# Third layer of a four-layer graph network: the row of score maxima is turned by one transposition and spread by a multiply, in place of eight transpositions and a copy

## The chip, the cores and the metric

One core of a Trainium2 chip runs the whole kernel. The metric is the device time of one execution in microseconds (us); lower is better. TensorE is called PE here, VectorE DVE, ScalarE ACT, GpSimd POOL and SyncE SP, as in the profile.

## The reference

Eight graphs (batches) of 1024 nodes with 128 features pass through four layers, each of which adds its result to x. The third layer, which the change touches, is attention with eight heads of 16 features over the 1024 nodes, then two layer norms and a small feed-forward part:

```python
qkv = jnp.einsum('fnc,ck->fnk', x, w_qkv)
...
scores = jnp.einsum('fnhd,fmhd->fhnm', q, k) / jnp.sqrt(jnp.asarray(D, x.dtype))
mask = (adj > 0)[None, None, :, :]
scores = jnp.where(mask, scores, jnp.asarray(-1000000000.0, x.dtype))
attn = jax.nn.softmax(scores, axis=-1)
t = jnp.einsum('fhnm,fmhd->fnhd', attn, v).reshape(F, N, C)
```

The softmax runs over the neighbours m of a node n, so each node of each head needs the maximum of its masked scores (1024 maxima a head).

## The kernel before

The kernel is written by hand: every engine has its own instruction list, in program order, and semaphores with fixed counts join them. A loop goes over the eight batches; a batch is one layer after the other, and within the loop nothing of the third layer overlaps with another layer except the loading of inputs.

In the third layer the scores of a head are made twice, as products of bfloat16 parts of q and k that are stacked to 96 rows (`K2 = 96`, six terms of 16 features) in `stq` and `stk`, two views of the tensor `arena`.

- **Natural scores** (`natural_scores(k)` on PE, L1448; for the first head L1451): a block of 128 nodes n by 512 neighbours in one of two PSUM banks. DVE's `row_max(k)` (L1050, after a tiny memset at L329) adds the mask and takes the minimum of the negated scores; the second half of a block writes the node's result as a bfloat16 column of `mneg`. A head has 16 such steps (8 blocks, two halves) and so 8 columns of 128 maxima. PE may write block k when `row_max(k-2)` is done (`nat_used`); DVE waits for `nat_ps`.
- **The turn of the maxima**: `max_row(h)` on PE (L1469) transposes the eight columns, one at a time, into row 96 of a PSUM bank, 1024 bfloat16 values side by side; `row_out(h)` on DVE (L1058) copies that one row into row 96 of `stq`.
- **Transposed scores** (`scores2(n, half)`, L1481, and a mask product L1484 for the tiles that are masked here): 128 neighbours by 512 nodes, with 97 rows: row 96 of `stk` holds ones, so that each node's maximum is subtracted in the same product. n counts eight tiles a head, 64 in all. The first tile of a head waits for `row_out` of that head (`mrow_ready`).
- ACT takes the exponential (L661), POOL masks five tiles of eight afterwards (L500), and `values2` on PE (L1501, eight products for two tiles) multiplies with the values. `context_out` on DVE (L1063) takes a head's result out of PSUM.

The order is written out by hand. Natural scores run more than a head ahead of the transposed ones: four a pair of tiles, one in the even step and three in the odd step. `max_row(h + 1)` stands on PE in step 5 of each head, after the third natural product of that step and ahead of `values2`; on DVE `row_out(h + 1)` stands at the same step, after the three `row_max` of that step and ahead of the `row_max` of the next:

```python
if jt == 5 and h + 1 < H1:
    row_out(h + 1)
```

Only for head 0 is it otherwise: `max_row(0)` and `row_out(0)` stand after natural product 17, ahead of the first transposed scores. SP issues the copies that fill the stacks of heads 0 and 2 to 7 and the row of ones (L399); ACT issues those of head 1.

Of the kernel before, what the change touches and what calls it, by code (L numbers as in the profile page):

```python
# [19 lines left out]
BF16 = mybir.dt.bfloat16  # L20
I32 = mybir.dt.int32
ALU = mybir.AluOpType
# [3 lines left out]
P = 128  # L26
NT = 8
N = P * NT
# [3 lines left out]
H1, DH1 = 8, 16  # L32
# [6 lines left out]

TERMS2 = [(0, 0), (0, 1), (1, 0), (0, 2), (2, 0), (1, 1)]  # L40
K2 = len(TERMS2) * DH1
SINK = 40.0
LEAD = 8

# [12 lines left out]
def made_by(kind, n):  # L57

    return MAKER1[:n].count(kind)
# [40 lines left out]
def program(nc, x, adj, w, out, B):  # L100
    with ExitStack() as ctx:
        def sb(name, shape, dt=F32):
            return ctx.enter_context(nc.sbuf_tensor(name, shape, dt))
# [7 lines left out]
        ps = ctx.enter_context(nc.psum_tensor("ps", [P, 8, HALF], F32))  # L111
# [3 lines left out]
        ident_b = sb("ident_b", [P, P], BF16)  # L115
        neg_ident_b = sb("neg_ident_b", [P, P], BF16)
        ones = sb("ones", [P, H1 * (DH1 + 1)])
        ones_b = sb("ones_b", [1, N], BF16)
        tick = sb("tick", [1, 4])
        act_tick = sb("act_tick", [1, 2])  # L120
        pick = sb("pick", [P, 2, DH0])
# [54 lines left out]
        mneg = sb("mneg", [P, 2, NT], BF16)  # L176
        junk = sb("junk", [P, 3, HALF], BF16)
        bias3 = sb("bias3", [P, 3])
        cols = sb("cols", [P, 3])
# [10 lines left out]
        stq = arena[:, 0, :].bitcast(BF16).rearrange("p (h n) -> p h n", n=N)  # L190
        stk = arena[:, 1, :].bitcast(BF16).rearrange("p (h n) -> p h n", n=N)
# [103 lines left out]
        mrow_ps = signal("mrow_ps", H1)  # L295
        mrow_ready = signal("mrow_ready", H1)
        ones_row = signal("ones_row", 16)
# [70 lines left out]
        @block.sync  # L368
        def _(sp):
            for dst, src in LOADS:  # L370
                loaded.by(sp.dma_start(dst, src), 16)
            sp.wait_ge(set_pool.sem, 14)
            x_landed.by(sp.dma_start(xin[:, :, :], x_v[0]), 16)

            def batch(b, last):

                if not last:
                    sp.wait_ge(x_freed.sem, x_freed.at(b, 2))
                    x_landed.by(sp.dma_start(xin[:, :, :], x_v[b + 1]), 16)


                sp.wait_ge(gam8_ready.sem, gam8_ready.at(b, 1))
                for h in range(1, H1):
                    if h >= 5:
                        sp.wait_ge(over1.sem, over1.at(b, 2 * made_by("G", 4 * (h - 3))))
                    gam_in[h % 4].by(sp.dma_start(
                        gam[:, h % 4, :], gamp[h:P:H1, :].unsqueeze(1).broadcast_to([P // H1, H1, N])), 16)

                sp.wait_ge(part_h.sem, part_h.at(b, 4))
                for part in range(3):  # L390
                    if part == 1:
                        sp.wait_ge(mid_ready.sem, mid_ready.at(b, 2))
                    elif part == 2:
                        sp.wait_ge(parts_ready.sem, parts_ready.at(b, 2))
                    for t, pair in enumerate(TERMS2):
                        for side in range(2):
                            if pair[side] == part:
                                copy_stack(sp, 0, t, DH1, side, part, 0, 0)
                ones_row.by(sp.dma_start(stk[K2:K2 + 1, :, :],  # L399
                                         ones_b[0:1, :].unsqueeze(1).broadcast_to([1, H1, N])), 16)  # L400
                for h in range(2, H1):
                    for t, pair in enumerate(TERMS2):
                        for side in range(2):
                            copy_stack(sp, h, t, DH1, side, pair[side], h * DH1, h)
                sp.wait_ge(x_done.sem, x_done.at(b, 1))
                x_stored.by(sp.dma_start(out_v[b], xr[:, :, :]), 16)

            if B > 1:
                with sp.Fori(0, B - 1) as b:
                    batch(b, False)  # L410
            batch(B - 1, True)
            sp.wait_ge(x_stored.sem, x_stored.at(B, 0))

# [288 lines left out]
        def _(ve):  # L702
# [56 lines left out]
            seq(ve.tensor_scalar(cols[:, 0:1], bcol[:, 3:4], SHIFT, None, ALU.add))  # L759
            seq(ve.memset(bias3[:, 2:3], -SINK))  # L760
            seq(ve.tensor_scalar(brow[:, BE2, :], brow[:, BE2, :], -1.0, None, ALU.add))
# [39 lines left out]
            def batch(b, last):  # L801
# [154 lines left out]
                for u in range(2 * NT):  # L956
                    c, half = u // 2, u % 2
# [4 lines left out]
                    for pair in range(2):  # L962
                        n = 2 * u + pair
# [49 lines left out]
                for k, n in enumerate(VEC_AT):  # L1013
                    h = n // 4
# [12 lines left out]
                    for odd in range(2):  # L1027
                        jt = 2 * (n % 4) + odd
# [26 lines left out]
                def row_out(h):  # L1055

                    ve.wait_ge(mrow_ps.sem, mrow_ps.at(b, h + 1))
                    mrow_ready.by(ve.tensor_copy(stq[K2:K2 + 1, h, :], ps[K2:K2 + 1, 4 + h % 2, :].bitcast(BF16)))  # L1058

                def context_out(h):  # L1060

# [26 lines left out]
                for n in range(H1 * NT):  # L1088
                    h, jt = n // NT, n % NT
# [74 lines left out]
        def _(pe):  # L1164
# [3 lines left out]
            for n in range(5):  # L1168
                ins = pe.transpose(ps[:, n // 4, (n % 4) * D:(n % 4 + 1) * D], raw_w[:, n, :], ident[:, :])
            ins.then_inc(set_pe.sem, 1)  # L1170
            pe.wait_ge(set_dve.sem, setup_marks["nat"])
            for jt in range(NT):
# [3 lines left out]
                for it in range(NT):  # L1176
                    ins = pe.transpose(bank[:, it * P:(it + 1) * P], nat01[:, it, jt * P:(jt + 1) * P],
                                       ident_b[:, :])
                ins.then_inc(set_pe.sem, 1)
            pe.wait_ge(set_dve.sem, setup_marks["turn"])  # L1180
            for half in range(2):
                for jt in range(NT):
                    ins = pe.matmul(ps[0:1, 4 + half, :], ones_k[:, 0:1], mask_t[:, jt, half * HALF:(half + 1) * HALF],
                                    start=(jt == 0), stop=(jt == NT - 1))
# [29 lines left out]
            def batch(b, last):  # L1214
# [115 lines left out]
                for u in range(2):  # L1330
                    for half in range(2):
                        ins = pe.matmul(ps[:, 6 - 2 * u + half, :], wrow[:, u, :], hT[:, half * HALF:(half + 1) * HALF], start=True, stop=True)  # L1332
# [3 lines left out]
                for t in range(NT):  # L1336
                    ins = pe.matmul(ps[:, (2, 3, 7)[t // 3], t % 3 * (D + 2 * H1):(t % 3 + 1) * (D + 2 * H1)],
                                    hT[:, t * P:(t + 1) * P], w1cat[:, :], start=True, stop=True)
# [57 lines left out]
                for t in range(NT):  # L1396
                    ins = pe.matmul(ps[:, 6, H1:H1 + 1], w1[:, t, :], ones[:, 0:1], start=(t == 0), stop=(t == NT - 1),
                                    skip_group_check=True)
# [4 lines left out]
                for n in range(len(MAKER1)):  # L1403
                    h = n // 4
# [17 lines left out]
                for t in range(NT):  # L1422
                    if t % HT == 0:
                        turned_out(2)(t // HT)
                    ins = pe.matmul(ps[:, 4 + t // HT, t % HT * D:(t % HT + 1) * D],
                                    bufd[:, t, :], wT[:, 4, :], start=False, stop=True, skip_group_check=True)
# [12 lines left out]
                def natural_scores(k):  # L1439
# [7 lines left out]
                    if h:  # L1447
                        ins = pe.matmul(ps[:, 6 + k % 2, :], stq[0:K2, h, rows], stk[0:K2, h, cols], start=True, stop=True)  # L1448
                    else:
# [12 lines left out]
                def max_row(h):  # L1462

                    pe.wait_ge(nat_used.sem, nat_used.at(b, (h + 1) * 2 * NT))
                    if h >= 2:
                        pe.wait_ge(ctx2_out.sem, ctx2_out.at(b, h - 1))
                    row = ps[K2:K2 + 1, 4 + h % 2, :].bitcast(BF16)
                    for it in range(NT):
                        ins = pe.transpose(row[:, it * P:(it + 1) * P], mneg[:, h % 2, it:it + 1], ident_b[:, :])  # L1469
                    mrow_ps.by(ins)  # L1470

                def scores2(n, half):

                    h, jt = n // NT, n % NT
                    if jt == 0:
                        pe.wait_ge(mrow_ready.sem, mrow_ready.at(b, h + 1))
                    if n >= 2:
                        pe.wait_ge(p2_ready.sem, p2_ready.at(b, n - 1))
                    cols = slice(half * HALF, (half + 1) * HALF)
                    blocked = not masked_late(n)  # L1480
                    ins = pe.matmul(ps[:, 2 * (n % 2) + half, :], stk[0:K2 + 1, h, jt * P:(jt + 1) * P],  # L1481
                                    stq[0:K2 + 1, h, cols], start=True, stop=not blocked)
                    if blocked:
                        ins = pe.matmul(ps[:, 2 * (n % 2) + half, :], neg_ident_b[:, :], block_t[:, jt, cols],  # L1484
                                        start=False, stop=True)
                    if half:
                        s2_ready.by(ins)
# [49 lines left out]
                for n in range(H1 * NT):  # L1537
                    h, jt = n // NT, n % NT
# [21 lines left out]
                for half in range(2):  # L1560
                    turned_out(4)(half)
                    lin_ps.by(pe.matmul(ps[:, half, :], ffn1[:, :], hT[:, half * HALF:(half + 1) * HALF],
                                        start=True, stop=True))
# [12 lines left out]
                for t in range(NT):  # L1576
                    ins = pe.matmul(ps[0:1, 3, 0:F3], ones[:, 0:1], v3[:, t, 0, :], start=(t == 0),
                                    stop=(t == NT - 1))
# [11 lines left out]
                for jt in range(NT):  # L1590
                    pe.wait_ge(step3_ready.sem, step3_ready.at(b, jt + 1))
                    for it in range(NT):
                        ins = pe.matmul(ps[:, 4 + it // 2, (it % 2) * F3:(it % 2 + 1) * F3],  # L1593
                                        maps[:, jt, it * P:(it + 1) * P], vf3[:, jt, :],
                                        start=False, stop=(jt == NT - 1), skip_group_check=True)
# [42 lines left out]
```

## Time and profile before

| | |
|---|---|
| median of 3 runs | 3102.18 us (3093.28 to 3103.3) |
| the profiled execution's own time | 3102.21 us |
| its span in the trace | 3100.4 us |
| PE busy | 2623.8 us (85%) |
| DVE busy | 2261.0 us (73%) |
| ACT busy | 1568.6 us (51%) |
| POOL busy | 1554.0 us (50%) |

A span is the time from the first to the last instruction in the trace; the rest of the execution's time lies around it. Busy shares are means over stages that have different limits, so the text goes by the stretch of the third layer, which in the first batch lies from about 260 to 386 us.

### The profile page before, as it was taken

The numbers are of one execution on the slowest core, as the hardware profiler recorded it, in microseconds if no ns is written. First come the engines' busy times: TensorE is split into PE (matmuls) and PEld (weight loads), VectorE is DVE, ScalarE is ACT, GpSimd is POOL, SyncE is SP. The second block draws the span as 40 slices with busy tenths as digits, with TensorE's granted clock in tenths as the row PEclk, the third lists the DMA queues.
The fourth block names the chain that finished last, engine by engine and source line by source line (L and its number), as shares of the span: only waits on it lengthen the run. The fifth ranks groups of instructions, "written<-read, shape, count | busy, mean of one in ns | idle before, by whom it ended". The sixth has DMA issues, their size and how long they took to land.

```text
span 3100.4 us, 48803 instructions
## 1 busy us (share of the span) xinstructions
PE 2623.8 (85%) x15413; PEld 1092.0 (35%) x15413; DVE 2261.0 (73%) x6636; ACT 1568.6 (51%) x1685; POOL 1554.0 (50%) x786
## 2 busy tenths in 40 slices
PE   2888978889888898888988898887988879888897
PEld 1233352333533234332343323433334333433334
DVE  4786768777587866868758686686866868668775
ACT  0573625745357553565445554454644646357361
POOL 1464715656246562556525565254743547346471
PEclk9998999989899898989999899898999989999898
DMA  2021000210002100101002010020100210002100
GB/s 82 1 55 38 5 2 14 48 42 1 8 10 47 42 1 8 40 18 40 1 8 48 17 33 1 8 55 19 24 1 8 55 24 19 1 8 48 35 8 8
DMA packets 55358, 72.29 MB, mean 23 GB/s; under 512 B 15472, under 2 KB 34544, under 8 KB 55088
## 3 DMA queue, kind: packets, MB, share of 16 engines
q1 hardware_dynamic: 52016, 65.78, 9.2%
q10 hardware_dynamic: 3072, 3.15, 0.5%
q8 instruction: 140, 2.29, 0.3%
q14 instruction: 130, 1.06, 0.1%
HBM read 10.03 MB, written 4.19 MB: 5 GB/s over the span
## 4 chain that ended last, share of the span: by engine, by line
issue 37%; POOL 29%; PE 21%; DVE 6%; ACT 5%; POOLq 0%; ACTq 0%; DVEq 0%; DMA 0%
POOL maps L500 15%; PE ps L1593 4%; POOL parts L482 4%; PE ps L1296 3%; POOL maps L482 3%; PE ps L1306 3%; PE ps L1282 2%; ACT maps L587 2%; PE ps L1244 2%; POOL rstd L450 2%; POOL hn L482 2%; PE ps L1332 1%; PE ps L1220 1%; DVE maps L967 1%; PE ps L1210 1%
## 5 line engine op out<-in xcount | busy, mean ns | idle before, releaser
L500 POOL TENSOR_TENSOR maps<-maps,mask_t 128x1024 f32<-128x1024 f32 x304 | 643.3, 2134 | 235.6 <-ACT maps L661 234.9
L661 ACT ACTIVATE maps<-ps,bias 128x1024 f32<-128x1024 f32 x512 | 565.2, 1113 | 342.8 <-PE ps L1481 251.1
L1029 DVE SCALAR_TENSOR_TENSOR maps<-ps,ew,mask_t 128x1024 f32<-128x1024 f32 x336 | 405.8, 1273 | 34.3 <-PE ps L1349 34.3
L1050 DVE CUSTOM_DVE_ANT_0 junk<-ps,block_n,mhalf 128x512 bf16<-128x512 f32 x512 | 358.0, 747 | 59.2 <-issue 58.2
L1448 PE MATMUL ps<-arena 96*128 96x512 bf16 x896 | 353.2, 400 | 55.7 <-DMA arena<-parts 29.2
L1050 DVE CUSTOM_DVE_ANT_0 junk<-ps,block_n 128x512 bf16<-128x512 f32 x512 | 330.4, 687 | 59.1 <-issue 57.8
L967 DVE SCALAR_TENSOR_TENSOR maps<-ps,nlim_t 128x1024 f32<-128x1024 f32 x256 | 298.2, 1205 | 89.2 <-PE ps L1282 89.1
L1481 PE MATMUL ps<-arena 97*128 97x512 bf16 x1024 | 348.7, 386 | 0.0
L587 ACT ACTIVATE maps<-maps 128x1024 f32<-128x1024 f32 x256 | 268.3, 1056 | 150.4 <-DVE maps L967 146.3
L1229 PE MATMUL ps<-block_t,ident_b 128*128 128x512 bf16 x984 | 237.9, 393 | 87.1 <-DVE mv L838 87.1
L450 POOL TENSOR_TENSOR rstd<-mv,neg_half 128x4 f32<-128x4 f32 x96 | 95.6, 1010 | 419.0 <-DVE mv L838 419.0
L1501 PE MATMUL ps<-maps,v 128*32 128x512 f32 x2048 | 279.1, 603 | 0.0
L1374 PE MATMUL ps<-maps,arena 128*32 128x512 f32 x1600 | 219.3, 648 | 43.3 <-POOL maps L482 22.1
L1448 PEld LDWEIGHTS ps<-arena 96*128 96x128 bf16 x896 | 87.0, 97 | 412.1 <-DVE mneg L1050 173.5
L1282 PE MATMUL ps<-parts 32*128 32x512 f32 x1024 | 202.0, 680 | 24.6 <-DVE maps L967 12.4
L482 POOL TENSOR_TENSOR parts<-parts,mask_t 128x1024 f32<-128x1024 f32 x88 | 186.8, 2141 | 28.1 <-ACT parts L633 28.1
L1296 PE MATMUL ps<-maps,pick 128*32 128x512 f32 x1024 | 143.6, 634 | 53.2 <-ACT maps L587 53.2
L559 ACT ACTIVATE hn<-xr,shift,rstd 128x128 f32<-128x128 f32 x72 | 32.9, 489 | 295.1 <-DVE shift L848 292.8
L1229 PEld LDWEIGHTS ps<-block_t,ident_b 128*128 128x128 bf16 x984 | 94.1, 100 | 219.3 <-DVE mv L838 110.7
L509 POOL TENSOR_TENSOR xr<-xr,arena 128x1024 f32<-128x1024 f32 x8 | 18.8, 2351 | 297.2 <-ACT arena L689 297.2
L1484 PE MATMUL ps<-block_t,neg_ident_b 128*128 128x512 bf16 x416 | 162.6, 391 | 0.0
L482 POOL TENSOR_TENSOR maps<-maps,mask_t 128x1024 f32<-128x1024 f32 x64 | 135.7, 2141 | 10.0 <-ACT maps L633 10.0
(254 smaller groups left out, 4360.9 us busy)
## 6 DMA issues: line engine op xcount, KB each, us to landing
arena<-gsum SPq DMA_DIRECT2D x56, 512.0 KB, 5.4
arena<-parts SPq DMA_DIRECT2D x672, 32.0 KB, 2.0
maps<-in_adj SPq DMA_DIRECT2D x1, 4096.0 KB, 12.9
xin<-in_x SPq DMA_DIRECT2D x8, 512.0 KB, 3.9
out_x<-xr SPq DMA_DIRECT2D x8, 512.0 KB, 3.2
arena<-parts ACTq DMA_DIRECT2D x96, 32.0 KB, 2.0
wqkv<-in_L_gnn_w_qkv SPq DMA_DIRECT2D x1, 192.0 KB, 4.8
ffn<-in_L_gnn_w SPq DMA_DIRECT2D x2, 64.0 KB, 3.4
```

What stands on the lines that cost most here:

```text
L482: cut1_ready.by(gp.tensor_tensor(tile, tile, mask_t[:, 2 * (n % 4) + odd, :], ALU.mult))
L500: gated.by(gp.tensor_tensor(tile, tile, mask_t[:, n % NT, :], ALU.mult))
L587: p0_ready.by(act.activation(maps[:, n % 8, :], maps[:, n % 8, :], ACT.Exp, scale=-CLIP))
L661: p2_ready.by(act.activation(maps[:, n % 8, :].rearrange("p (a n) -> p a n", a=2), ps[:, 2 * (n % 2):2 * (n % 2) + 2, :], ACT.Sigmoid, bia ...
L967: clip_ready.by(ve.scalar_tensor_tensor(maps[:, n % 8, :].rearrange("p (a n) -> p a n", a=2), ps[:, 2 * pair:2 * pair + 2, :], 1.0, nlim_t ...
L1029: made1_ready.by(ve.scalar_tensor_tensor(made1[:, 2 * (k % RING1) + odd, :], ps[:, 2 * (h % 2):2 * (h % 2) + 2, :].rearrange("p a n -> p ( ...
L1050: nat_used.by(ve.tensor_tensor_reduce(junk[:, k % 3, :], ps[:, 6 + k % 2, :], block_n[:, it, half * HALF:(half + 1) * HALF], -1.0, half_mi ...
L1229: pe.matmul(ps[:, 0, :], ident_b[:, :], block_t[:, 0, 0:HALF], start=True, stop=True)
L1282: ins = pe.matmul(ps[:, h, :], qk0[rows, 1, c * P:(c + 1) * P], qk0[rows, 0, half * HALF:(half + 1) * HALF], start=True, stop=True)
L1448: ins = pe.matmul(ps[:, 6 + k % 2, :], stq[0:K2, h, rows], stk[0:K2, h, cols], start=True, stop=True)
L1481: ins = pe.matmul(ps[:, 2 * (n % 2) + half, :], stk[0:K2 + 1, h, jt * P:(jt + 1) * P], stq[0:K2 + 1, h, cols], start=True, stop=not blocked)
L1501: ins = pe.matmul(ps[c:c + 32, 4 + h % 2, :], v2[:, jt + odd, h, :], maps[:, (2 * m + odd) % 8, half * HALF:(half + 1) * HALF], start=(m % ...
```

## The change

The eight columns `mneg[:, h % 2, :]` are transposed at once, by one product with eight stationary columns, into eight rows (96 to 103, `KM = K2 + NT`) of 128 bfloat16 values: row t holds the maxima of block t. DVE then writes eight rows of 1024 values into `stq` by a multiply: the turned rows, read again for each of eight blocks, times an identity of eight whose elements are each read 128 times in a row. Row t keeps its values in block t and is zero elsewhere. Rows 96 to 103 of `stk` hold ones, so the scores' product has 104 rows and sums the eight to the same maximum. The DMA that writes the ones fills eight rows where it filled one.

```diff
+KM = K2 + NT
...
-        ones_b = sb("ones_b", [1, N], BF16)
+        ones_b = sb("ones_b", [NT, N], BF16)
...
-                ones_row.by(sp.dma_start(stk[K2:K2 + 1, :, :],
-                                         ones_b[0:1, :].unsqueeze(1).broadcast_to([1, H1, N])), 16)
+                ones_row.by(sp.dma_start(stk[K2:KM, :, :],
+                                         ones_b[:, :].unsqueeze(1).broadcast_to([NT, H1, N])), 16)
...
-                    mrow_ready.by(ve.tensor_copy(stq[K2:K2 + 1, h, :], ps[K2:K2 + 1, 4 + h % 2, :].bitcast(BF16)))
+                    turned_max = ps[K2:KM, 4 + h % 2, :].bitcast(BF16)[:, 0:P]
+                    mrow_ready.by(ve.tensor_tensor(
+                        stq[K2:KM, h, :].rearrange("p (t n) -> p t n", n=P),
+                        turned_max.unsqueeze(1).broadcast_to([NT, NT, P]),
+                        ident_b[K2:KM, K2:KM].unsqueeze(2).broadcast_to([NT, NT, P]), ALU.mult))
...
-                    row = ps[K2:K2 + 1, 4 + h % 2, :].bitcast(BF16)
-                    for it in range(NT):
-                        ins = pe.transpose(row[:, it * P:(it + 1) * P], mneg[:, h % 2, it:it + 1], ident_b[:, :])
-                    mrow_ps.by(ins)
+                    mrow_ps.by(pe.transpose(ps[K2:KM, 4 + h % 2, :].bitcast(BF16)[:, 0:P], mneg[:, h % 2, :],
+                                            ident_b[:, :]))
...
-                    ins = pe.matmul(ps[:, 2 * (n % 2) + half, :], stk[0:K2 + 1, h, jt * P:(jt + 1) * P],
-                                    stq[0:K2 + 1, h, cols], start=True, stop=not blocked)
+                    ins = pe.matmul(ps[:, 2 * (n % 2) + half, :], stk[0:KM, h, jt * P:(jt + 1) * P],
+                                    stq[0:KM, h, cols], start=True, stop=not blocked)
```

The order of everything else stays. On DVE, around the turn in step 5 of a head, the rows before are these (ISA at L1050 is the row maximum and its result's write, MEMSET is the tiny one ahead of it):

```order
507 L329 MEMSET tick 1x1 [waits nat_ps]
508 L1050 ISA junk,mhalf<-ps,block_n 128x512
509 L1050 ISA mhalf 128x1
510 L1058 COPY arena<-ps 1x1024 [waits mrow_ps]
511 L1047 REGISTER_ALU
512 L329 MEMSET tick 1x1 [waits nat_ps]
```

And these of the change (line numbers are one or two higher):

```order
507 L330 MEMSET tick 1x1 [waits nat_ps]
508 L1051 ISA junk,mhalf<-ps,block_n 128x512
509 L1051 ISA mhalf 128x1
510 L1060 TENSOR_TENSOR arena<-ps,ident_b 8x1024 [waits mrow_ps]
511 L1048 REGISTER_ALU
512 L330 MEMSET tick 1x1 [waits nat_ps]
```

Nothing moved; a two-input multiply of 8 by 1024 elements stands where the copy of 1 by 1024 stood, ahead of the next row maximum. On PE, at the same step, the two rows of L1469 (one and seven transpositions) become one row of 8x128 with the same waits.

## Rows read from the trace of the kernel before

**Rows 1.** Windows of 14 us: busy time of each engine, granted clock, DMA share, GB/s.

```profile
330.00:344.00 14.00, 13.65 (x80) 4.27 (x78) 12.15 (x51) 8.97 (x9) 10.64 (x6) 1.00 0.01 2
```

**Rows 2.** Timeline of DVE at a turn: start us, us, instruction, idle before.

```profile
315.99 0.69 DVE L1050 CUSTOM_DVE_ANT_0 junk<-ps,block_n 128x512 bf16<-128x512 f32 x1
...
317.95 0.70 DVE L1058 COPY arena<-ps 1x1024 bf16<-1x1024 bf16 x1
318.90 0.06 DVE L329 MEMSET tick<- 1x1 f32 x1 [0.26 <-PE ps L1448]
318.98 0.69 DVE L1050 CUSTOM_DVE_ANT_0 junk<-ps,block_n 128x512 bf16<-128x512 f32 x1
...
322.17 0.75 DVE L1050 CUSTOM_DVE_ANT_0 junk<-ps,block_n,mhalf 128x512 bf16<-128x512 f32 x1 [0.62 <-issue]
```

**Rows 3.** Timeline of PE at the same turn.

```profile
316.74 0.39 PE L1448 MATMUL ps<-arena 96*128 96x512 bf16 x1 [0.28 <-DVE mhalf L1050]
317.06 0.44 PE L1469 MATMUL ps<-ident_b,mneg 128*1 128x128 bf16 x5
...
317.50 1.02 PE L1501 MATMUL ps<-maps,v 128*32 128x512 f32 x5
318.46 0.39 PE L1448 MATMUL ps<-arena 96*128 96x512 bf16 x1
...
319.77 0.38 PE L1448 MATMUL ps<-arena 96*128 96x512 bf16 x1
...
321.74 0.39 PE L1448 MATMUL ps<-arena 96*128 96x512 bf16 x1
```

**Rows 4.** Groups by line and shape, whole span: busy us, mean ns, idle before.

```profile
L329 DVE MEMSET tick<- 1x1 f32 x1296 | 76.5, 59 | 14.1 <-PE ps L1448 12.7
...
L881 DVE TENSOR_TENSOR maps<-ps,parts 128x1024 f32<-128x1024 f32 x16 | 19.6, 1225 | 18.9 <-ACT parts L575 18.9
...
L1058 DVE COPY arena<-ps 1x1024 bf16<-1x1024 bf16 x64 | 44.6, 697 | 11.7 <-PE ps L1469 9.8
```

**Rows 5.** Timeline of all engines at the turn of head 0, first batch.

```profile
274.32 1.03 PE L1448 MATMUL ps<-arena 96*128 96x512 bf16 x2 [4.25 <-DMA arena<-parts]
...
275.29 1.01 PE L1469 MATMUL ps<-ident_b,mneg 128*1 128x128 bf16 x8
...
276.23 1.03 PE L1448 MATMUL ps<-arena 96*128 96x512 bf16 x2
276.33 0.70 DVE L1058 COPY arena<-ps 1x1024 bf16<-1x1024 bf16 x1
...
277.15 0.69 DVE L1050 CUSTOM_DVE_ANT_0 junk<-ps,block_n 128x512 bf16<-128x512 f32 x1
277.18 0.59 PE L1481 MATMUL ps<-arena 97*128 97x512 bf16 x1
```

**Rows 6.** Timeline of DVE at the turn of head 7, first batch.

```profile
372.11 0.70 DVE L1058 COPY arena<-ps 1x1024 bf16<-1x1024 bf16 x1 [1.23 <-PE ps L1469]
```

**Rows 7.** Windows around head 0 of the first two batches (columns as in rows 1).

```profile
274.30:279.30 5.00, 4.98 (x18) 1.88 (x18) 3.39 (x13) 0.39 (x3) 2.00 (x1) 0.50 0.24 52
279.30:281.30 2.00, 1.37 (x4) 0.19 (x2) 1.78 (x8) 0.89 (x1) 0.00 (x0) 0.89 0.25 56
...
656.00:661.00 5.00, 5.00 (x13) 1.61 (x11) 3.34 (x16) 2.23 (x2) 2.12 (x1) 0.50 0.24 53
661.00:663.00 2.00, 1.92 (x7) 0.56 (x5) 1.73 (x10) 1.38 (x2) 0.28 (x1) 0.74 0.22 49
```

**Rows 8.** Line 1058 in a window of either batch: first and last start, us.

```profile
L1058 DVE COPY arena<-ps x2: 697/697/697, 276.3 to 290.0; 1x1024 bf16<-1x1024 bf16 x2
...
L1058 DVE COPY arena<-ps x2: 697/698/698, 650.4 to 666.6; 1x1024 bf16<-1x1024 bf16 x2
```

**Rows 9.** DMA issues: KB each, median us from issue to landing.

```profile
arena<-gsum SPq DMA_DIRECT2D x56, 512.0 KB, 5.4
arena<-parts SPq DMA_DIRECT2D x672, 32.0 KB, 2.0
```

## The prediction

> **What bounds the kernel now.** I read the windows of the third layer first. In steady heads a window of 14 us holds 13.65 us of PE and 12.15 us of DVE at a granted clock of 1.00 [rows 1], ACT and POOL well below: PE and DVE both nearly fill the period, so the next question is which of them the other waits for at the turn. That is in the two timelines of one turn [rows 2, 3], read side by side.
>
> DVE's row maximum at 315.99 must end before PE writes the third natural product of the odd step at 316.74, 0.75 us after that row maximum started, with 0.28 us of waiting on PE: here PE waits for DVE. Then PE runs the eight transpositions (317.06 to 317.50), the eight value products, and at 318.46 the next natural product. DVE has copied its row by 317.95 + 0.70 = 318.65 and then waits 0.26 us for that product, until 318.90; its row maximum starts at 318.98. From 318.46 PE runs without a gap, six products of 0.22 us to the natural one at 319.77 and on to the one at 321.74; DVE is idle 0.62 us ahead of 322.17. So between 317.06 and 321.74 the chain is PE's and the transpositions lie on it; DVE has a little slack behind its copy, 0.26 us and no more. The wait of 0.26 us stands 48 times in the span, six heads in each of eight batches, 12.7 us in all [rows 4].
>
> **The change part by part.** Seven of eight transpositions go. Eight take 0.44 us, 0.055 each [rows 3], so PE comes to the natural product 0.39 us earlier, 318.07 instead of 318.46.
>
> The copy becomes a multiply with two inputs, 1024 elements a row on eight rows. The copy takes 697 ns for 1024 elements; the only two-input operation of the trace with 1024 elements out of PSUM takes 1225 ns, 1.2 ns an element [rows 4]. Neither row has two 2-byte inputs, so these are the two ends: 0.70 and 1.22 us. I take 1.22. The multiply is nearest to that row by kind (two inputs, one from PSUM, the other a 2-byte tensor), and it reads one input without moving on within 128 elements, which the copy never does.
>
> A rule of the Trainium skill (Vector Engine (DVE) Microarchitecture Reference, 5.1 Performance modes) bears on this and speaks against the change: two elements a cycle need every operand to be 2 bytes wide and to step by one, and an element read 16 times over as an input of a two-input operation was seen at one a cycle. By that rule the sum is the one of the upper end below, by the copy's row that of the lower end; no run here shows it yet.
>
> What is behind the multiply: the next memset and row maximum on DVE, and behind them PE's natural product two further on. At head 0 the row maximum starts 0.12 us after the copy's end with nothing to wait for (276.33 + 0.70 = 277.03, then 277.15) [rows 5]. So after the multiply of a steady head it starts at 317.95 + 1.22 + 0.12 = 319.29 instead of 318.98. PE's natural product of 319.77 needs that row maximum plus 0.75 us: 320.04. PE itself could be there at 319.77 - 0.39 = 319.38. The step is therefore 0.27 us later than before, PE's gain of 0.39 us has become a wait, and nothing behind it takes the delay up: PE runs on without a gap to 321.74, and DVE's next row maximum waits for that product. The first transposed score waits for the multiply too, until 317.95 + 1.22 + 0.15 = 319.32 (the 0.15 from 277.03 to 277.18 in [rows 5]); it and its mask product are done with PE's issue by 319.76, inside the wait already counted. Six heads a batch: 6 x 0.27 = 1.6 us. The point from which the multiply costs: 317.95 + d + 0.12 + 0.75 = 319.77, d = 0.95 us. At 0.70 us the step would come at 319.52, 0.25 us earlier.
>
> Head 0: the copy at 276.33 starts when DVE is free, not when the transpositions end, and the first transposed score follows at 277.18 [rows 5]. Fewer transpositions give nothing there; the multiply moves the score and the row maximum by 1.22 - 0.70 = 0.52 us, and PE's products behind them follow at once. +0.5 us.
>
> Head 7: DVE has run out of row maxima and waits 1.23 us for the transpositions [rows 6]. The multiply can start 0.39 us earlier and ends 0.39 - 0.52 = 0.13 us later; PE has its value products in between. Bounds: -0.39 us (PE's saving goes through whole) and +0.13 (the scores waited for the copy). I take -0.2.
>
> A batch: 0.5 + 1.6 - 0.2 = 1.9 us; eight batches: +15 us.
>
> **The clock behind head 0.** PE stands still for 4.25 us ahead of 274.32, waiting for the stack of head 1 [rows 5], and the granted clock is then at its lower level, 1.2 GHz. From 274.30 to 279.30 PE is busy 4.98 of 5.00 us; directly behind it the clock rises to 2.4 GHz (0.89 as a mean of 279.30 to 281.30) [rows 7]. In the second batch the same work did not raise it; PE stopped now and then afterwards, was busy without a break from 656 to 661, and the clock rose behind that. The third batch repeats the second; the other five rise as early as the first or earlier. From the first turn to the second it is 290.0 - 276.3 = 13.7 us in the first batch and 666.6 - 650.4 = 16.2 us in the second [rows 8]: a late rise costs 2.5 us.
>
> The change takes busy time out of this stretch: seven of eight transpositions, which at the low clock stand from 275.29 to 276.23, so 0.82 us, while the score behind them comes 0.52 us later. PE then stands still for about 1.3 us between 275.4 and 277.7, where it did not stop before. In none of the eight batches did the clock rise with such stops right ahead. The lower end is 0 (it rises as before), the upper 2.5 us in each of the six early batches, 15 us. I take the upper: the rows of the second and third batch show that this stretch only just suffices. It is the less certain term.
>
> **Parts that I cost at nothing.** 104 instead of 97 rows in the scores: between 318.46 and 319.77 natural products of 96 rows, scores of 97 and a mask product of 128 follow one another at 0.22 us alike [rows 3], so the number of rows costs no time. The ones are 128 KB instead of 16. Transfers of 32 and 512 KB land after 2.0 and 5.4 us [rows 9], which puts 128 KB at 2.7 us; only the first transposed score at 277.18 needs them, and PE's wait of 4.25 us for the stack of head 1 lies ahead of it [rows 5], which covers 0.7 us more. If they held up that stack's copies, it would be by 2.7 - 2.0 = 0.7 us a batch, 5.6 us in all; those copies sit in another queue, ACT's, so I count nothing.
>
> **Sum.** Against the profiled execution's 3102.21 us, which equals the median of the runs shown (3102.18): 3102.2 + 15 + 15 = 3132 us, 1.0% slower.
>
> **The rivals.**
> - The clock rises as before. For it: the new stops are short, and elsewhere in the heads PE stops for 0.2 to 0.3 us [rows 3] at a clock of 1.00. Against: there it is already high, here it has to rise. 3117 us.
> - The change pays: DVE's multiply runs at the copy's rate, or in any case under the 0.95 us from which the chain is PE's again. Then each steady head gains 0.25 us (at 0.70), head 7 0.39, head 0 nothing: 8 x (1.5 + 0.39) = 15 us. 3087 us, and 3102 if the clock rises late all the same, since the transpositions are gone in this case too. For it: both inputs and the output are 2 bytes wide as the copy's are. Against: the input read in place.
> - The multiply's extra 0.52 us is hidden: DVE is idle 0.26 us behind the copy and 0.62 us three row maxima later, which together is more. It would hold if PE's natural product did not need the first of those row maxima so soon. Then PE's 0.39 us are won, but at head 0 +0.5 stays: no better than 3102 - 8 x (6 x 0.39 - 0.5) = 3087, about 3102 with the late clock. Against: the slack of 0.62 us lies behind the product that needs the result.
> - The larger transfer holds up head 1's stack: 3132 + 6 = 3138 us.
>
> **How the numbers follow.** Forecast (slow multiply, late clock in most batches) 0.55; slow multiply, clock as before 0.23; larger transfer on top 0.07; the multiply at the copy's rate 0.08; delay hidden 0.07. The two last split between faster and no change, by the clock. About 0.3%, 9 us, is what a measurement of this kernel can tell from no change. Slower than 3111 us hold the first three, 0.85, less a little for smaller delays in the second case: 0.82; no change 0.11; faster 0.07. The range reaches down into the second case's smaller delays and leaves out most of the last two cases: 3106; and up to the transfer and a clock rise that comes later still than in the second batch: 3141.
>
> **What would show it.** The multiply's row: 1.2 us (right) or 0.7 us (wrong). The wait of 0.26 us behind it gone, and the period from turn to turn 0.27 us longer. The first period of a batch at 16 to 17 us in nearly all batches instead of two, with the clock at 0.50 until some ten microseconds behind the first turn; where it stays near 14.2, the clock's term is wrong. The wait for head 1's stack still near 4.2 us. A multiply under 0.95 us, or PE without a wait at the natural product behind the first scores, would make the whole forecast wrong in sign.

## The result and the profile after: 1.4% slower, four microseconds above the range

The changed kernel takes 3145.22 us (median of four runs, 3137.87 to 3153.94), the kernel before 3102.74 (four runs, 3093.28 to 3106.09) on the same chip: ratio 1.0145, 95% interval 1.0119 to 1.0171. Its profiled execution took 3146.79 us. The sign was as forecast (3132, slower), the size lies above the range's upper end, 3141.

First the page of the changed kernel: span, then busy time, share and instructions of each engine.

```profile
span 3145.0 us, 47795 instructions
...
PE 2634.2 (84%) x14853; PEld 1068.3 (34%) x14965; DVE 2297.1 (73%) x6636; ACT 1569.7 (50%) x1685; POOL 1554.7 (49%) x786
```

The 448 transpositions are gone (their weight loads, 15413 to 14965), yet PE is busy 10 us longer: more of its products fall into time at the lower clock (the natural products took 400 ns in the mean before, 410 now). DVE has 36 us more, of which the multiply is 34 (78.7 against 44.6). The groups by line that answer to [rows 4] and the natural products (busy, mean ns, idle before):

```profile
L1060 DVE TENSOR_TENSOR arena<-ps,ident_b 8x1024 bf16<-8x1024 bf16 x64 | 78.7, 1230 | 8.4 <-PE ps L1472 6.7
...
L330 DVE MEMSET tick<- 1x1 f32 x1296 | 76.5, 59 | 3.9
...
L1453 PE MATMUL ps<-arena 96*128 96x512 bf16 x896 | 362.8, 410 | 74.1 <-DMA arena<-parts 37.4 <-DVE mhalf L1051 18.8 <-DVE mneg L1051 3.7
```

The multiply takes 1230 ns against the copy's 697, and the memset's wait behind it has fallen from 14.1 to 3.9 us: the 48 waits of 0.26 us are gone. Now DVE's timeline at the turn of [rows 2]:

```profile
324.07 0.69 DVE L1051 CUSTOM_DVE_ANT_0 junk<-ps,block_n 128x512 bf16<-128x512 f32 x1
324.79 1.23 DVE L1060 TENSOR_TENSOR arena<-ps,ident_b 8x1024 bf16<-8x1024 bf16 x1
326.07 0.06 DVE L330 MEMSET tick<- 1x1 f32 x1
326.14 0.69 DVE L1051 CUSTOM_DVE_ANT_0 junk<-ps,block_n 128x512 bf16<-128x512 f32 x1
```

and PE's at the same turn, which answers to [rows 3]:

```profile
323.58 0.39 PE L1453 MATMUL ps<-arena 96*128 96x512 bf16 x1 [0.28 <-DVE mhalf L1051]
323.90 0.22 PE L1472 MATMUL ps<-ident_b,mneg 128*8 128x128 bf16 x1
...
324.93 0.39 PE L1453 MATMUL ps<-arena 96*128 96x512 bf16 x1
...
326.15 0.39 PE L1484 MATMUL ps<-arena 104*128 104x512 bf16 x1 [0.18 <-DVE arena L1060]
326.90 0.39 PE L1453 MATMUL ps<-arena 96*128 96x512 bf16 x1
...
328.87 0.39 PE L1453 MATMUL ps<-arena 96*128 96x512 bf16 x1
```

PE has its next natural product 1.35 us after the one ahead of the transposition (324.93 - 323.58), before it was 1.72. The one behind that comes 1.97 us later instead of 1.31, and the fourth is 5.29 us from the first, before 5.00: PE's gain has become a wait for DVE, and 0.29 us is lost. Head 0 of the first batch, all engines, which answers to [rows 5]:

```profile
277.75 1.03 PE L1453 MATMUL ps<-arena 96*128 96x512 bf16 x2 [6.40 <-DMA arena<-parts]
278.72 0.27 PE L1472 MATMUL ps<-ident_b,mneg 128*8 128x128 bf16 x1
279.16 1.23 PE L1453 MATMUL ps<-arena 96*128 96x512 bf16 x2 [0.17 <-DVE mhalf L1051]
279.75 1.23 DVE L1060 TENSOR_TENSOR arena<-ps,ident_b 8x1024 bf16<-8x1024 bf16 x1
281.13 0.59 PE L1484 MATMUL ps<-arena 104*128 104x512 bf16 x1 [0.74 <-DVE arena L1060]
```

Two things to see: PE's new stops of 0.17 and 0.74 us, forecast as about 1.3 us together, and a wait for head 1's stack of 6.40 us instead of 4.25, not forecast. The windows from there on, as in [rows 7] (the clock is the third figure from the right, of 2.4 GHz):

```profile
277.70:282.70 5.00, 3.80 (x8) 1.09 (x10) 3.92 (x13) 0.26 (x2) 2.00 (x1) 0.50 0.21 48
282.70:287.70 5.00, 4.44 (x10) 1.10 (x9) 3.52 (x17) 1.69 (x2) 0.00 (x0) 0.50 0.24 54
287.70:290.70 3.00, 3.00 (x8) 1.01 (x7) 1.95 (x7) 1.55 (x2) 2.12 (x1) 0.50 0.25 55
290.70:293.00 2.30, 1.99 (x7) 0.54 (x5) 2.17 (x10) 1.71 (x3) 0.42 (x1) 0.85 0.24 52
```

PE is busy 3.80 us of the first 5.00, where it was 4.98 (0.22 us of the difference is a mask product whose record is missing from the trace), and the clock leaves 1.2 GHz only after 290.70, 13 us behind the stack's arrival; before it did 5 us behind it.

**Where the 45 us are.** From the starts in the timelines I cut each batch at PE's first natural product of the layer, the first one of head 1, and the starts of `row_out` at turns 0, 1, 6 and 7, and summed each stretch over the eight batches (us; two profiles of either kernel, the second ones from the last experiment). The forecast is the prediction's, sorted into the same stretches.

| stretch | before | changed | forecast | measured |
|---|---|---|---|---|
| first product to head 1's first | 125.4, 120.0 | 135.4, 135.2 | 0 | +10 to +15 |
| to turn 0 | 16.1, 16.1 | 15.9, 16.0 | 0 | 0 |
| turn 0 to 1 | 114.0, 116.4 | 131.0, 131.3 | 8 x 0.5 + 15 = +19 | +15 to +17 |
| turns 1 to 6 (40 periods) | 557.8, 557.8 | 569.3, 569.3 | 40 x 0.27 = +10.8 | +11.5 |
| turn 6 to 7 | 98.9, 98.9 | 98.2, 98.2 | 8 x (0.27 - 0.39) = -1.0 | -0.7 |
| everything else | 2188.2, 2188.9 | 2195.2, 2193.6 | 8 x (0.39 - 0.2) = +1.5 | +5 to +7 |
| span | 3100.4, 3098.0 | 3145.0, 3143.6 | +30 | +44.6, +45.6 |

Four of the six stretches came near their forecast. The first did not, and without its 10 us the time would lie inside the range. "Everything else" has 3 to 6 us more than forecast. Of it, the stretch from the start of turn 7 to the start of `context_out` for head 7 is 135.6 us in both profiles of before and 136.9 in both of the changed kernel, +1.3 where 1.5 was forecast; what is left lies outside the heads.

### The profile page after: what moved, and what is told of

It reads as the page before. It is cut to its first block, busy times and chain, and to the rows that moved or that the text cites. A ratio compares the mean times of both kernels' runs of the same rounds, so it can differ in the third digit from the quotient of the medians.

```text
span 3145.0 us, 47795 instructions
## 1 busy us (share of the span) xinstructions
PE 2634.2 (84%) x14853; PEld 1068.3 (34%) x14965; DVE 2297.1 (73%) x6636; ACT 1569.7 (50%) x1685; POOL 1554.7 (49%) x786
## 4 chain that ended last, share of the span: by engine, by line
issue 38%; POOL 29%; PE 21%; DVE 7%; ACT 5%; POOLq 0%; DVEq 0%; ACTq 0%
POOL maps L501 15%; PE ps L1596 4%; POOL parts L483 4%; PE ps L1301 3%; POOL maps L483 3%; PE ps L1311 3%; PE ps L1287 2%; ACT maps L588 2%; PE ps L1249 2%; POOL hn L483 2%; POOL rstd L451 1%; PE ps L1337 1%; PE ps L1225 1%; DVE maps L968 1%; PE ps L1215 1%
## 5 line engine op out<-in xcount | busy, mean ns | idle before, releaser
L1453 PE MATMUL ps<-arena 96*128 96x512 bf16 x896 | 362.8, 410 | 74.1 <-DMA arena<-parts 37.4
L1484 PE MATMUL ps<-arena 104*128 104x512 bf16 x1024 | 356.5, 393 | 17.3 <-DVE arena L1060 13.5
L1504 PE MATMUL ps<-maps,v 128*32 128x512 f32 x2048 | 269.9, 603 | 0.0
L1484 PEld LDWEIGHTS ps<-arena 104*128 104x128 bf16 x1024 | 100.7, 100 | 128.0 <-issue 48.1
```

What stands on the lines that cost most here:

```text
L1484: ins = pe.matmul(ps[:, 2 * (n % 2) + half, :], stk[0:KM, h, jt * P:(jt + 1) * P], stq[0:KM, h, cols], start=True, stop=not blocked)
L1504: ins = pe.matmul(ps[c:c + 32, 4 + h % 2, :], v2[:, jt + odd, h, :], maps[:, (2 * m + odd) % 8, half * HALF:(half + 1) * HALF], start=(m % ...
```

## The experiments

**The larger transfer alone.** The theory was that the ones of 128 KB hold up head 1's stack; the rival, that the stack comes late for other reasons. The first kernel is the one before with ones in eight rows (of which it reads one):

```diff
-        ones_b = sb("ones_b", [1, N], BF16)
+        ones_b = sb("ones_b", [NT, N], BF16)
...
-                ones_row.by(sp.dma_start(stk[K2:K2 + 1, :, :],
-                                         ones_b[0:1, :].unsqueeze(1).broadcast_to([1, H1, N])), 16)
+                ones_row.by(sp.dma_start(stk[K2:KM, :, :],
+                                         ones_b[:, :].unsqueeze(1).broadcast_to([NT, H1, N])), 16)
```

> The kernel before with one part of the change: the row of ones is written on eight rows (128 KB instead of 16), of which the scores read one as before. Theory A (the larger transfer holds up the issue of the copies for head 1 that PE waits for): from the first natural product of the third layer to the first one of head 1 takes about 16.9 us a batch instead of 15.7, 10 us in all, and the time is about 3113 us. Rival (the changed kernel's longer wait there comes from the clock or from other work and not from this transfer): this stretch stays at 15.7 us and the time at 3102.

Measured: 3109.01 us against 3103.31, ratio 1.002 (1.0006 to 1.0034). The first stretch takes 134.9 us, as in the changed kernel; steady periods are those of before, turn 0 to 1 takes 111.2. The median is up by 5.7 us, less than that stretch and less than the forecast 10. In the profiled execution (3110.62 us) turn 0 to 1 was 3 to 5 us shorter than in the profiles of before; whether that holds for the other nine runs is not shown.

The second is the changed kernel with the same transfer issued earlier, as soon as the second layer of the same batch has done with that memory (in the first batch at 239.7 us, where ACT's copies begin at 264.6):

```diff
+                sp.wait_ge(hn1_ready.sem, hn1_ready.at(b, H1 // 2))
+                ones_row.by(sp.dma_start(stk[K2:KM, :, :],
+                                         ones_b[:, :].unsqueeze(1).broadcast_to([NT, H1, N])), 16)
                 sp.wait_ge(part_h.sem, part_h.at(b, 4))
...
-                ones_row.by(sp.dma_start(stk[K2:KM, :, :],
-                                         ones_b[:, :].unsqueeze(1).broadcast_to([NT, H1, N])), 16)
```

> The changed kernel with the transfer of ones issued earlier, as soon as the second layer has done with that memory, in place of between the copies of the stacks. Theory A (transfer holds up the copies): the stretch up to the first product of head 1 falls from 16.9 back to about 15.7 us a batch, and the time by 10 us to about 3135. Rival (the transfer costs nothing): no change, 3145 us. Both theories leave the multiply at 1.23 us, the period at 14.23 us and the late clock rise as they are.

Measured: 3130.56 us, 1.0102 (1.0078 to 1.0125), 14.7 us under the changed kernel; the first stretch is back at 120.8 us, turn 0 to 1 stays at 132.2.

The sharpest view is what PE waited in total ahead of natural products for the copies of stacks (us, times). Before:

```profile
  DMA arena<-parts: 31.6, 9
```

changed:

```profile
  DMA arena<-parts: 41.7, 9
```

and with the early transfer:

```profile
  DMA arena<-parts: 28.8, 9
```

Over all eleven profiles of this study: 41.7, 42.4, 42.9, 42.5 and 48.9 us in the five with eight rows of ones in the old place, 24.5 to 31.6 in the six with one row or with the transfer moved. How it is held up stands in the queues. Timeline of SP and ACT in the kernel before: the issue of the ones, then the longest issue of either queue that starts within 4 us behind it (start, us the issue took):

```profile
266.62 0.75 SPq L399 DMA_DIRECT2D arena<-ones_b  x1
267.52 0.80 ACTq L365 DMA_DIRECT2D arena<-parts  x1
269.29 0.61 SPq L365 DMA_DIRECT2D arena<-parts  x1
```

and in the changed kernel:

```profile
268.21 0.84 SPq L400 DMA_DIRECT2D arena<-ones_b  x1
269.11 2.42 ACTq L366 DMA_DIRECT2D arena<-parts  x1
269.68 1.85 SPq L366 DMA_DIRECT2D arena<-parts  x1
```

The second issue of ACT behind the ones takes 2.42 us and the second of SP 1.85, and both end at 271.53. This repeats in all eight batches of the changed kernel (longest issue of ACT within 4 us behind the ones 1.79 to 2.42, of SP 1.77 to 2.24). Before, in the same place of its eight batches, SP's longest took 0.60 to 1.05 us and ACT's 0.74 to 1.50; ahead of the ones ACT's took up to 2.04, so ACT was held up now and then already.

The packets show more. ACT's copies run on queue q10, SP's on q1. In the kernel before both move from 268.90 to 270.40, 2.3 us behind the issue of the ones (packets, MB, time as a share of 16 engines):

```profile
q10 hardware_dynamic: 73, 0.08, 27.3%
q1 hardware_dynamic: 75, 0.07, 24.8%
```

In the changed kernel, at the same distance (270.50 to 272.00), only SP's queue moves:

```profile
q1 hardware_dynamic: 46, 0.08, 47.2%
```

In each batch of both profiles of the changed kernel q10 stands still for 1.0 to 1.7 us between its first and its last packet; in those of before never for more than 0.9. The delay of the first stretch is all in these issues: ACT's twelve, from the start of the first to the end of the last, add up over the eight batches to 71.2 us before, 81.4 in the changed kernel and 66.7 with the early transfer. Against before that is +10.2 and -4.5 us, where the first stretch has +10.0 and -4.6. What an issue itself waits for is not in the trace, nor whether it is the bytes or the eight rows of the transfer that hold ACT's packets up.

**The multiply's operand.** If the element that is read 128 times over makes the multiply slow, an identity spread out once to 8 x 1024 makes it fast; the rival was that any two-input operation out of PSUM takes 1.2 us. On the changed kernel, with one more copy at the start:

```diff
+            seq(ve.tensor_copy(eye8[K2:KM, :].rearrange("p (t n) -> p t n", n=P),
+                               ident_b[K2:KM, K2:KM].unsqueeze(2).broadcast_to([NT, NT, P])))
...
-                        ident_b[K2:KM, K2:KM].unsqueeze(2).broadcast_to([NT, NT, P]), ALU.mult))
+                        eye8[K2:KM, :].rearrange("p (t n) -> p t n", n=P), ALU.mult))
```

> The changed kernel with the identity of eight written out once, ahead of the loop, as eight rows of 1024 elements, so that the multiply reads both inputs step by step; it does the same work otherwise. Theory (the input read in place makes the multiply slow): the multiply takes about 0.70 us instead of 1.23, the period from turn to turn falls from 14.23 to about 13.65 us, below the 13.93 of the kernel before, the first score of head 0 comes 0.5 us earlier, and the time falls by 48 x 0.58 + 8 x 0.5 = 32 us to about 3113. Rival (a multiply with an input in PSUM takes 1.2 us whatever the second input is): the multiply stays at 1.23 us and the time at 3145.

Measured: 3111.16 us, 1.0031 (1.0014 to 1.0047). The group of the multiply (busy, mean ns, idle before):

```profile
L1063 DVE TENSOR_TENSOR arena<-ps,eye 8x1024 bf16<-8x1024 bf16 x64 | 44.6, 697 | 8.5 <-PE ps L1475 6.7
```

The operand it was, and not the input in PSUM. The steady periods fall to 548.0 us and turn 6 to 7 to 93.9: 9.8 and 5.0 us under before, together the 15 us that the rival of a paying change was priced at. They do not show in the total because the first stretch (133.4) and turn 0 to 1 (125.9) keep their cost. In the latter the clock still rises late in all eight batches, though PE stops at head 0 for 0.17 and 0.21 us only.

**The clock, from both sides.** If PE's new stops at the low clock delay its rise, filling them on the changed kernel must bring the first period back, and a stop put into the kernel before must lengthen it. The rival: the longer period is the multiply's own delay. The fill writes into banks that the next scores overwrite; nothing reads it:

```diff
                 max_row(0)
+                for _ in range(2):
+                    pe.matmul(ps[:, 0, :], ident_b[:, :], block_t[:, 0, 0:HALF], start=True, stop=True)
...
+                for _ in range(2):
+                    pe.matmul(ps[:, 0, 0:3 * P], ident_b[:, :], block_t[:, 0, 0:3 * P], start=True, stop=True)
```

> The changed kernel with four products added on PE at the turn of head 0 that nobody reads: two of 512 columns behind the transposition and two of 384 behind the natural products 18 and 19, so that PE does not stop between the transposition and the first score. Theory C (the stops at head 0 keep the clock at its lower level): the clock rises some 3 us behind the first turn in most batches, the first period falls from 16.4 to about 14.2 us, and the time by 8 x 2.2 = 17 us to about 3128. Rival (the rise depends on something else, such as what came before the wait for head 1's stack): the first period stays at 16.4 us and the time at 3145.

Measured: 3137.66 us, 1.0117 (1.0092 to 1.0141). Windows around head 0, where the multiply starts at 278.1 and takes 1.23 us:

```profile
276.00:281.00 5.00, 4.86 (x14) 1.70 (x15) 3.92 (x13) 0.33 (x2) 2.00 (x1) 0.57 0.22 49
281.00:283.00 2.00, 1.19 (x4) 0.19 (x2) 1.76 (x8) 1.11 (x1) 0.00 (x0) 1.00 0.27 59
```

The clock is up by 281 with the multiply as slow as ever, and turn 0 to 1 takes 108.7 us instead of 131.0. Of these 22 us the total shows 7.6: in this profile the stretch for the stack (137.3) and the time outside these stretches (2205.5) are longer by 2 and 10 us. I have no explanation for the second.

The other side, the kernel before with one memset of DVE that nothing reads:

```diff
+        pad = sb("pad", [1, HALF])
...
+                ve.memset(pad[:, :], 0.0)
                 row_out(0)
```

> The kernel before with one memset of 512 elements on DVE (about 0.55 us) ahead of the copy of head 0, into a place that nobody reads, so that PE stops there about as long before the first scores as behind the multiply; transpositions, copy and ones are as before. Theory C (a stop on PE at head 0 keeps the clock low): the first period rises from 14.3 (mean of eight batches) to about 16.5 us in nearly all batches, of which 0.55 directly, so +17 us, about 3120. Rival (only the missing transpositions or what the changed kernel does elsewhere hold the clock down): +0.55 us a batch, 4 us in all, about 3107.

Measured: 3122.81 us against 3104.52, 1.0063 (1.0039 to 1.0087). The first score now has a stop of 0.41 us ahead of it, and its windows stay low:

```profile
274.00:279.00 5.00, 4.37 (x16) 1.66 (x16) 3.84 (x15) 0.63 (x1) 1.39 (x1) 0.50 0.23 52
279.00:284.00 5.00, 4.44 (x11) 1.32 (x11) 3.95 (x17) 1.60 (x2) 0.35 (x1) 0.50 0.22 47
284.00:289.00 5.00, 4.57 (x16) 1.31 (x14) 4.30 (x20) 3.34 (x3) 3.14 (x2) 0.80 0.23 51
```

The first period is 15.8 to 16.2 us in the eight batches, in sum 127.4 against 114.0 and 116.4, and the stretch ahead of turn 0 has 4 us for the memset itself. With no multiply and no larger transfer in it, the late rise alone costs 11 to 13 us. It is counted against a kernel in which the rise is late now and then already: in two of the eight batches of its first profile and in four of its second, without a stop at the turn.

**All three repairs, and without the fill.** If the three causes are all, they add. The first kernel has the early ones, the wide identity and the fill; the second leaves out the fill. Their edits are the ones above.

> The changed kernel with all three repairs: identity written out, ones issued earlier, four unread products at head 0. If the three costs are separate and add up: products up to head 1 at 15.1 to 15.7 us, first period about 13.3, the five steady periods 13.70, the last 11.74; against the kernel before 0 to -4, -7, -10 and -5 us, so about 3080. If they are one and the same cost seen at three places, it ends near the 3111 us of the run with the identity written out alone.

> The changed kernel with the identity written out and ones issued earlier, without the products at head 0. Additive: the first period stays at about 15.7 us (late clock), the rest as with all three repairs: 8 x 2.4 = 19 us above that run, about 3099, within 0.3% of the kernel before. If the late clock comes from the longer wait for head 1's stack, the first period falls with the wait, to about 13.5 us, and the time to about 3080.

Measured: 3085.64 us with all three, 0.9928 (0.9902 to 0.9955), faster than both kernels; 3103.95 without the fill, 1.0005 (0.9985 to 1.0025). Turn 0 to 1 takes 113.1 us in the first and 126.4 in the second, all other stretches of the third layer agree within 0.2 us, and the times differ by 18.3 us, 5 more than that stretch, which stays open. In the first, DVE's turn is the one that the change could have had:

```profile
318.34 0.70 DVE L1064 TENSOR_TENSOR arena<-ps,eye 8x1024 bf16<-8x1024 bf16 x1
319.09 0.06 DVE L331 MEMSET tick<- 1x1 f32 x1
319.16 0.69 DVE L1055 CUSTOM_DVE_ANT_0 junk<-ps,block_n 128x512 bf16<-128x512 f32 x1
```

In the second the clock is still low behind the turn (274.8) although the multiply is short:

```profile
280.00:285.00 5.00, 4.89 (x12) 1.74 (x13) 3.34 (x16) 1.94 (x2) 2.12 (x1) 0.50 0.24 53
```

**Both kernels once more**, for how much a stretch scatters between executions.

> The kernel before, unchanged, profiled once more. The stretches outside the third layer's heads added to 2188 us in its first profile and to 2195 in that of the changed kernel, 7 us that the change does not touch. If they only vary from execution to execution, this profile shows some other value between about 2185 and 2205; the third layer's periods stay at 13.94 us.

> The changed kernel, unchanged, profiled once more. If the 7 us outside the third layer's heads are variation, this profile shows some other value there; if the change makes them, it shows 2195 us again and the kernel before 2188. The third layer's parts repeat: up to head 1 135 us in all, first periods 131, steady period 14.23 us.

Measured: 3099.76 and 3145.43 us in one run each. Outside the third layer's stretches the kernel before has 2188.9 us again and the changed one 2193.6, so 5 of the 7 us came back; the 1.3 us behind turn 7 are the part that is traced to the change. The stretches are the second figures of the table above: those inside the heads repeat to 0.3 us (turn 0 to 1 of the kernel before to 2.4), the one that waits for the stack to 5.4 us, the rest to 1.6.

## Why the prediction was wrong, step by step

- **The multiply: right in size, by one of its two reasons.** Forecast 1.22 us, measured 1.23. I took it because a row with 4-byte operands was the nearest by kind, and because one input is read in place. The kind was not it: the same multiply with the identity written out takes 0.70 us. The Trainium skill (Vector Engine (DVE) Microarchitecture Reference, 5.1 Performance modes) lets an operand that does not step by one take away the second element a cycle; the trace agrees with it at both ends, 1230 ns with the identity read in place and 697 with it spread out.
- **The steady turn: right.** The wait of 0.26 us went, PE's 0.39 us became a wait for the row maximum, and a period is 0.29 us longer (11.5 / 40), forecast 0.27. The wide identity showed the reverse at its price too.
- **Head 7: right**, -0.09 us a batch in the period that ends there (0.7 / 8), forecast -0.12; and +0.16 behind it (1.3 / 8), forecast +0.19.
- **The clock: right in kind and nearly in size.** The period behind the first turn is 16.1 to 16.7 us in all eight batches; in the first profile of before it was 13.2 to 13.7 in six, and 16.2 and 16.1 in two. With head 0's own 0.5 us the forecast was 19 us, measured 15 to 17. Part of the size is luck: in the second profile of before four batches were late, so what the change adds hangs on the execution it is compared with. Counted from the stack's arrival, the clock rose 10.6 to 14.4 us later in all 48 batches of the six profiles with a stop at head 0 (both of the changed kernel, ones early, wide identity, both together, memset), 3.6 to 6.6 us later in all 16 batches with the fill, and 3.5 to 5.7 us later in 17 of the 24 batches with neither (both profiles of before, larger ones alone), late in the other seven. So with such a stop every batch rose late, whether the multiply took 0.70 or 1.23 us; but a late rise also came without one, and what decides it there is open.
- **"Parts that I cost at nothing" failed, for the ones of 128 KB.** I let the transfer matter only to the score that reads it, and bounded a delay of the stack by the difference of two landing times, 0.7 us a batch, 5.6 in all, at a chance of 0.07, because "those copies sit in another queue, ACT's". Measured: +10 us against the first profile of before, +15 against the second, and -14.7 us in total when the transfer was moved away. So the step that failed is the bound: another queue did not shield the copies. Its own landing was not the price: the issues behind it stood for about 2 us, on the queue of ACT as on SP's own, ACT's queue moved no packet for 1.0 to 1.7 us, and 12 copies of ACT stand behind one another there. In the first batch those twelve issues take 9.13 us together from 263.67 before, and 11.33 from 264.95 in the changed kernel (that later start lies ahead of the ones and is no part of this). The Trainium skill (DMA: Bandwidth & Descriptors, Issuing engines are not separate DMA queues) says that transfers started by different engines run on the same 16 DMA engines and interleave. The trace agrees as far as it shows ACT's issues and packets held up behind a transfer of SP; it does not show them interleave from 270.50 to 272.00, where q10 moved nothing. That the engines are shared was the point to weigh, in place of the word "queue".
- **The rest: open.** Outside these stretches both profiles of the changed kernel have 5 to 7 us more, of which 1.5 were forecast and 1.3 found, behind turn 7. The whole of it runs from 2184.6 to 2205.5 us over the eleven profiles without an order that the edits explain; the kernel with the early ones and the same slow multiply has 2185.3.

From forecast to measured, for the first pair of profiles: 30.3, and 10 of the transfer, 5.5 of the open rest, 0.8 of the other stretches together, less 2 of the clock with head 0, are 44.6. The range failed by the same step: its upper end allowed the transfer 5.6 us.

## What to carry to other kernels

A DMA that grows is priced at what is issued behind it, on all queues, and not only at the work that reads it; where the issue list leaves room, move it to a place where nothing is urgent. Where the clock has to rise, look at what an edit leaves empty and not only at what it removes: here 0.9 us of stops cost some 2 us of the period. And a broadcast input of a two-input operation is written out once if it is used 64 times: here that took it from 1230 to 697 ns.

## What the runs showed of the hardware

- A two-input multiply of 2-byte operands with one input in PSUM took 697 ns for 1024 elements, exactly as long as the copy out of PSUM ([rows 4]), although the PSUM row is read again for each of eight blocks; 1230 ns when the other input stood still within 128 elements. The tier table in the Trainium skill (VectorE: DVE Perf Modes, The perf-mode tier table) has a two-input operation with a PSUM operand at one element a cycle at most; the first number differs from it, and the measurement decides.
- With PE busy at 1.2 GHz, stops of 0.17 and 0.74 us at head 0 put the rise to 2.4 GHz off, from 4 to 6 us behind the stack's arrival (six of eight batches of the first profile of before) to 11.7 to 14.1 in every batch; stops of 0.17 and 0.21 us did so as well (10.7 to 12.5), and so did one of 0.41 us (12.3 to 13.8). Four products that nothing reads brought it back to 3.6 to 4.6. Without a stop it still came late (13 to 14 us) in the other two of the eight.
- A transfer of 128 KB between on-chip tensors, in packets of 2 KB, made single issues on both queues last about 2 us (1.77 to 2.42), where the longest took 0.60 to 1.50 with one of 16 KB; the other queue moved no packet for 1.0 to 1.7 us meanwhile.
